# Last stage of a two-block network: reads between exponentials, reciprocals on 128 partitions, split norms, splits, loads and stores

## The edit

All edits are in `tail_stage`. ScalarE reads the products of `extra(t)` between the two exponentials of a step, not behind them. The sums of the softmax are laid out as 128 partitions x 128 values (head and tile on the partitions), not 16 x 1024; the reciprocal is taken of that, and `spread` becomes four products of 128 columns with one selector for each tile. The first two norms and the last one are applied half by GpSimd and half by VectorE. For the first batch VectorE splits the queries while GpSimd splits the keys, and their stores are issued by SyncE and ScalarE. The weights are loaded through the same two queues, ScalarE's first norm no longer waits for them, and the last pair's output is moved by both queues.

```diff
+    SHARED = [0, 1, len(NORMS) - 1]
-        sel_h = mem.sb("sel_h", [HEADS, P])
+        sel_h = mem.sb("sel_h", [P, BT, HEADS, D])
-        sums = mem.sb("sums", [HEADS, 2, L])
-        recip = mem.sb("recip", [HEADS, L])
+        sums = mem.sb("sums", [P, 2, P])
+        recip = mem.sb("recip", [P, P])
...
+        def move_head(eng, g, j):
+            seq, pair = divmod(g, PAIRS)
+            head = 2 * pair + j
+            for c in range(2):
+                row, first = 32 * (2 * j + c), BT * head + 4 * c
+                eng.dma_start(sums[first:first + 4, seq % 2, :], oT[row + D:row + VW, g % 2, :].rearrange(
+                    "o (t c) -> o t c", c=P)).then_inc(moved[g % 2], 16)
+                eng.dma_start(oTa[D * head:D * head + D, seq % 2, 512 * c:512 * c + 512],
+                              oT[row:row + D, g % 2, :]).then_inc(moved[g % 2], 16)
+
+        def store_part(eng, w, seq):
+            dram, parts_of, split, done = ((q_dram, Q_PARTS, s["split_q"], q_stored),
+                                           (k_dram, K_PARTS, s["split_k"], k_stored))[w]
+            eng.wait_ge(split, seq + 1)
+            for c, p in enumerate(parts_of):
+                eng.dma_start(dram[seq:seq + 1, :, D * c:D * c + D, :].rearrange("a h d t -> (a h) d t"),
+                              part[:, w, p, :]).then_inc(done, 16)
...
         @block.sync
-                for dst, src in ((w_in[:], W), (ld[:], lora_down), ...
+                for dst, src in weight_loads[0::2]:
                     sp.dma_start(dst, src).then_inc(s["loaded"], 16)
...
-                for j in range(2):
-                    for c in range(2):
-                        ...
+                for j in range(2 if g + 1 < ALL_PAIRS else 1):
+                    move_head(sp, g, j)
...
-            store_parts(0)
+            store_part(sp, 0, 0)
...
         @block.gpsimd
-            own.step(pool.memset(sel_h[:], 1.0))
-            ...
-            pool.wait_ge(s["loaded"], 16 * LOADS)
-            pool.tensor_scalar(lin_bias[:, 0], b_row[:], 0.5, 1.0, ALU.mult, ALU.mult).then_inc(s["halved"], 1)
...
             def norm(kind, seq):
-                for q in range(BT):
+                if n in SHARED:
+                    pool.sem_inc(s["rstd"], 1)
+                for q in range(BT // 2 if n in SHARED else BT):
                     last = pool.tensor_scalar(xn[:, k, q], x_tok[:, BT * seq + q], rstd[:, q:q + 1], shift[:, q:q + 1],
                                               ALU.mult, ALU.add)
                 last.then_inc(s["normed"], 1)
                 pool.wait_ge(s["normed"], n + 1)
+                if n in SHARED:
+                    pool.wait_ge(s["normed_v"], SHARED.index(n) + 1)
+                if n == 0:
+                    pool.wait_ge(s["loaded"], 16 * LOADS)
+                    pool.tensor_scalar(lin_bias[:, 0], b_row[:], 0.5, 1.0, ALU.mult, ALU.mult).then_inc(s["halved"], 1)
...
             norm("0", 0)
             norm("q", 0)
-            for w in range(2):
-                split(0, w)
+            split(0, 1)
+            own.step(pool.memset(sel_h[:], 0.0))
+            pool.affine_select(out=sel_h[:], in_=sel_h[:], compare_op=ALU.not_equal, fill=1.0, base=0,
+                               pattern=[[-1, BT], [-BT, HEADS], [0, D]], channel_multiplier=1).then_inc(s["sel_made"], 1)
...
         @block.scalar
+                for dst, src in weight_loads[1::2]:
+                    act.dma_start(dst, src).then_inc(s["loaded"], 16)
...
-            act.wait_ge(s["loaded"], 16 * LOADS)
             guess_rstd("0", 0)
             for half in range(2):
                 read(("turn0", half, 0))
             guess_rstd("q", 0)
+            act.wait_ge(s["loaded"], 16 * LOADS)
             for kind in ("turnq", "q", "k", "v"):
                 for half in range(2):
                     read((kind, half, 0))
+            store_part(act, 1, 0)
             for t in range(ALL):
                 seq, i = divmod(t, STEPS)
-                for j in range(2):
-                    weights(t, j)
                 unit = extra(t)
+                weights(t, 0)
                 if unit and unit[0] in ON_ACT:
                     read(unit)
+                weights(t, 1)
...
             copy_out(ALL_PAIRS - 1)
+            act.wait_ge(s["oT"], ALL_PAIRS)
+            move_head(act, ALL_PAIRS - 1, 1)
...
         @block.tensor
                 elif kind == "spread":
                     pe.wait_ge(s["recip"], seq + 1)
-                    last = pe.matmul(out, sel_h[:], recip[:, cols], start=True, stop=True)
+                    pe.wait_ge(s["sel_made"], 1)
+                    for q in tiles:
+                        last = pe.matmul(out[:, P * (q % 4):P * (q % 4) + P], sel_h[:, q].rearrange("p h d -> p (h d)"),
+                                         recip[:], start=True, stop=True)
...
         @block.vector
+            def finish_norm(kind, seq):
+                n = NORM[kind, seq]
+                v.wait_ge(s["rstd"], SHARED.index(n) + 1)
+                for q in range(BT // 2, BT):
+                    last = v.tensor_scalar(xn[:, n % 2, q], x_tok[:, BT * seq + q], rstd[:, q:q + 1], shift[:, q:q + 1],
+                                           ALU.mult, ALU.add)
+                last.then_inc(s["normed_v"], 1)
+
+            def split_queries():
+                v.wait_ge(s["read_a"], READ[PLACE["q", 1, 0] + 1][1])
+                own.step(v.tensor_copy(part[:, 0, 0, :], full[:, 0, :]))
+                own.step(v.tensor_tensor(full[:, 0, :], full[:, 0, :], part[:, 0, 0, :], ALU.subtract))
+                own.step(v.tensor_copy(part[:, 0, 1, :], full[:, 0, :]))
+                v.tensor_tensor(part[:, 0, 2, :], full[:, 0, :], part[:, 0, 1, :], ALU.subtract).then_inc(s["split_q"], 1)
...
             take(4, m1[:], d_[0:RANK, 0:C])
             v.tensor_copy(bv_wide[:], bv[:].broadcast_to([P, P])).then_inc(s["w_copied"], 1)
+            finish_norm("0", 0)
...
             stats("q", 0)
+            finish_norm("q", 0)
+            split_queries()
...
             stats("1", BATCHES - 1)
+            finish_norm("1", BATCHES - 1)
```

More of the change, by code:

```diff
@@ L1253, in tail_stage @@
         ps_o = mem.ps("ps_o", [P, 512])
-        names = ("own loaded set halved w_mm w_copied w_ready aggr guess pool_own normed biased m_mm read_v read_a xnT "
+        names = ("own loaded sel_made rstd normed_v set halved w_mm w_copied w_ready aggr guess pool_own normed biased m_mm read_v read_a xnT "
                  "split_q split_k v_ready added peak peak_copied peak_work peak_split s_mm prob pv oT recip "
@@ L1264, in tail_stage @@
         block = stack.enter_context(nc.Block())
+        def move_head(eng, g, j):
[14 more added lines that the diff above has]
+                              part[:, w, p, :]).then_inc(done, 16)
+        weight_loads = ((ld[:], lora_down), (lu[:], lora_up), (da[:], down_aux), (ua[:], up_aux), (w_in[:], W),
+                        (b_row[:], b.rearrange("(a c) -> a c", a=1).broadcast_to([P, C])),
+                        (bv[:], b_qkv[2 * C:3 * C].rearrange("(e a) -> e a", a=1)), (wp[:], w_proj),
+                        (bp_row[:], b_proj.rearrange("(a c) -> a c", a=1).broadcast_to([P, C])),
+                        (wqkv[:], w_qkv.rearrange("c (k e) -> c k e", k=3)),
+                        (bqk[:], b_qkv[0:2 * C].rearrange("(k e) -> e k", k=2)))
         @block.sync
@@ L1268, in _ @@
             with nc.allow_non_contiguous_dma(reason="one value per channel"):
[L1269 to L1274, removed]
+                for dst, src in weight_loads[0::2]:
                     sp.dma_start(dst, src).then_inc(s["loaded"], 16)
             def store_parts(seq):
[L1278 to L1283, removed]
+                for w in range(2):
+                    store_part(sp, w, seq)
             def load_pair(g):
@@ L1350, in _ @@
             pool.memset(ks[:], -1.0).then_inc(s["set"], 1)
-            own.step(pool.memset(sel_h[:], 1.0))
[L1352 to L1355, removed]
-            pool.wait_ge(s["loaded"], 16 * LOADS)
-            pool.tensor_scalar(lin_bias[:, 0], b_row[:], 0.5, 1.0, ALU.mult, ALU.mult).then_inc(s["halved"], 1)
-            pool.wait_ge(s["halved"], 1)
             def norm(kind, seq):
@@ L1379, in norm @@
                 pool.wait_ge(s["normed"], n + 1)
+                if n in SHARED:
[3 more added lines that the diff above has]
+                    pool.tensor_scalar(lin_bias[:, 0], b_row[:], 0.5, 1.0, ALU.mult, ALU.mult).then_inc(s["halved"], 1)
+                    pool.wait_ge(s["halved"], 1)
                 tok = x_tok[:, BT * seq:BT * seq + BT, :]
@@ L1434, in _ @@
         def _(act):
+            with nc.allow_non_contiguous_dma(reason="one value per channel"):
+                for dst, src in weight_loads[1::2]:
+                    act.dma_start(dst, src).then_inc(s["loaded"], 16)
             act.preload_act_table_set("natural_log_exp_and_others")
-            act.wait_ge(s["set"], 4)
```

(6 more changed lines are left out.)

## What the kernel has to compute

```python
x = x + 0.5 * moe(layernorm(x))
x = x + mamba(layernorm(x))
x = x + 0.5 * moe(layernorm(x))
x = x + 0.5 * lin(layernorm(x))      # W and up_aux @ (lora_up @ (lora_down @ down_aux)), bias b
x = x + attn(layernorm(x))
x = x + 0.5 * lin(layernorm(x))

def attn(x):                         # B, N, C = 4, 1024, 128; H, D = 16, 8
    qkv = (x @ w_qkv + b_qkv).reshape(B, N, 3, H, D)
    q, k, v = (moveaxis(qkv, 2, 0)[i] for i in range(3))
    scores = einsum("bqhd,bkhd->bhqk", q, k) * D ** -0.5
    out = einsum("bhqk,bkhd->bqhd", softmax(scores), v).reshape(B, N, C)
    return out @ w_proj + b_proj
```

## The kernel as it stood

| what | value |
|---|---|
| median of 3 runs | 2480.03 us (2470.71 to 2483.11) |
| profiled execution, its own time | 2466.52 us |
| its span in the trace | 2464.8 us |
| busy, share of the span: TensorE (PE) | 1889.5 us, 77% |
| VectorE (DVE) | 1962.0 us, 80% |
| ScalarE (ACT) | 1217.7 us, 49% |
| GpSimd (POOL) | 1073.4 us, 44% |
| start of the stage `tail` in the trace | about 1555 us |
| its first product for a maximum | 1612.26 us |
| its last maxima | about 2391 us |

### Profiler output for the unedited kernel

How to read it: one execution, slowest core, us unless ns; L and a number is a source line. 1 busy time by engine, 2 the same in 40 slices (tenths; PEclk the granted TensorE clock), 3 DMA queues, 4 the chain that set the end, 5 groups by cost and what they waited for, 6 DMA issues and landing times. The chain is left out here.

```text
span 2464.8 us, 26974 instructions
## 1 busy us (share of the span) xinstructions
PE 1889.5 (77%) x8301; PEld 665.9 (27%) x8301; DVE 1962.0 (80%) x3120; ACT 1217.7 (49%) x1716; POOL 1073.4 (44%) x956
## 2 busy tenths in 40 slices
PE   3773688888887888888865367279998998898995
PEld 3661122222222222222211367112222222221222
DVE  6336699999999999999898843288897798898972
ACT  0122555555565655555551012117774775676773
POOL 1660566666666676666662067502211301400101
PEclk9996777777778777777766589659997998998997
DMA  4123432233333322332130311210200020020000
GB/s 137 42 56 48 98 66 53 54 68 69 69 69 69 69 55 53 66 69 61 43 68 0 103 37 49 70 52 23 69 25 16 17 84 17 18 82 23 18 20 11
DMA packets 119758, 130.40 MB, mean 53 GB/s; under 512 B 33550, under 2 KB 68674, under 8 KB 119618
## 3 DMA queue, kind: packets, MB, share of 16 engines
q1 hardware_dynamic: 114498, 118.19, 20.5%
q0 software_dynamic: 5120, 10.50, 1.6%
HBM read 67.68 MB, written 24.64 MB: 37 GB/s over the span
## 5 line engine op out<-in xcount | busy, mean ns | idle before, releaser
L693 POOL TENSOR_TENSOR mamba_dBu<-mamba_u_rep,mamba_Bs 128x1024 f32<-128x1024 f32 x256 | 599.0, 2353 | 297.1 <-DVE mamba_hs L1052 218.2
L1687 DVE TENSOR_REDUCE tail_top<-tail_ps_m 128x1 f32<-128x512 f32 x1024 | 638.3, 683 | 104.1 <-PE tail_ps_m L1586 97.8
L1472 ACT ACTIVATE tail_pT<-tail_ps_s 128x1024 f32<-128x1024 f32 x512 | 505.3, 1022 | 284.6 <-PE tail_ps_s L1597 283.1
L800 ACT ACTIVATE mamba_psA<-mamba_dt_rep,mamba_aneg 128x512 f32<-128x512 f32 x512 | 349.6, 688 | 457.7 <-DVE mamba_hs L1052 456.6
L1586 PE MATMUL tail_ps_m<-tail_ks,tail_qs 48*128 48x512 bf16 x1024 | 352.6, 410 | 98.7 <-DVE tail_top L1687 52.5
L927 PE MATMUL mamba_psY<-mamba_hC,mamba_sel_y 128*64 128x512 f32 x1024 | 360.9, 794 | 63.4 <-DVE mamba_hC L1061 63.4
L1052 DVE TENSOR_TENSOR_SCAN mamba_hs<-mamba_psA,mamba_dBu 128x512 f32<-128x512 f32 x256 | 298.8, 1209 | 52.2 <-POOL mamba_dBu L693 33.0
L1052 DVE TENSOR_TENSOR_SCAN mamba_hs<-mamba_psA,mamba_state,mamba_dBu 128x512 f32<-128x512 f32 x256 | 314.3, 1270 | 30.0 <-POOL mamba_dBu L693 19.3
L1061 DVE TENSOR_TENSOR mamba_hC<-mamba_hs,mamba_psC 128x1024 f32<-128x1024 f32 x256 | 306.6, 1198 | 4.7 <-DVE mamba_hs L1052 3.3
L1597 PE MATMUL tail_ps_s<-tail_qs,tail_ks 51*128 51x512 bf16 x1024 | 306.7, 395 | 1.2 <-ACT tail_pT L1472 1.1
L1613 PE MATMUL tail_ps_o<-tail_pT,tail_v_aug 128*9 128x512 f32 x2048 | 280.6, 621 | 0.7 <-ACT tail_pT L1472 0.7
(11 more groups left out here) (274 smaller groups left out, 2093.5 us busy)
## 6 DMA issues: line engine op xcount, KB each, us to landing
mamba_Bs<-b_rows SPq DMA_DIRECT2D x32, 1024.0 KB, 10.1
mamba_dt_rep<-mamba_part SPq DMA_DIRECT2D x64, 256.0 KB, 4.6
mamba_u_rep<-mamba_part SPq DMA_DIRECT2D x64, 256.0 KB, 4.9
moe_w<-in_L_ffn_W_dram SPq DMA_DIRECT2D x16, 512.0 KB, 7.8
q_rows<-tail_part SPq DMA_DIRECT2D x24, 256.0 KB, 3.3
k_rows<-tail_part SPq DMA_DIRECT2D x24, 256.0 KB, 4.0
tail_qs<-q_rows SPq DMA_DIRECT2D x64, 96.0 KB, 2.5
tail_ks<-k_rows SPq DMA_DIRECT2D x64, 96.0 KB, 2.5
```

The source lines that it names most:

```text
L693: pool.tensor_tensor(dBu[:, g % B_RING], u_rep[:, k, 2 * h:2 * h + 2, :], Bs[:, k, p:p + 1, :].broadcast_to([P, 2, W]), ALU.mult).then_inc ...
L800: act.activation(psA[:, n % A_RING], dt_rep[:, u % 2, q], ACT.Exp, scale=aneg[:, layer(u), p, q:q + 1]).then_inc(s["dA"], 1)
L1472: act.activation(pT[:, t % 2, j, :], ps_s[:, j, :], ACT.Exp, scale=SCALE).then_inc(s["prob"], 1)
L1687: v.tensor_reduce(top[:, g % 2, j, q, c:c + 1], bank(("max", k, m)), AX.X, ALU.max).then_inc(s["read_v"], 1)
```

## On the chip

Change in run time: -2.9%.

The changed kernel takes 2406.38 us (median of 4 runs, 2394.61 to 2418.50) against 2480.07 us: a ratio of 0.9709, 95% interval 0.9654 to 0.9765. The profiled executions took 2466.52 us before and 2394.61 us after.

What follows compares the result with a forecast made beforehand. It took VectorE, busy some 93% of the loop, as the bound there. Terms 17 + 12 + 12 + 10 = 51 us, a few kept back for new waits, gave 2434 us, between 2416 and 2454 us.

Steps and rivals of the forecast that it cites:

- TensorE stands still behind them, so nearly all of it comes back: 17 us: In the loop: three of the four reciprocals, each 5.7 us shorter on VectorE, give back nearly all their time, 17 us.
- VectorE alone to be the bound of the loop: In the loop: VectorE was busy some 93% of it, and the chain runs through its maxima.
- The reads between the exponentials: In the loop: ScalarE reading extra products first saves most of 0.8 us at perhaps 15 of 36 reads, 12 us.
- The way to a slower kernel: In the loop: second exponential waits for the product; 36 steps could lose 54 us, giving 2495 us; slower by over 0.5%: 0.03.
- Ahead of the loop: Before the loop: one split goes, norms are halved and the first norm skips the weights' landing, together 12 us.
- one of two splits: Ahead of the loop: with queries and keys side by side, one split of some 6.5 us goes.
- sharing the second norm: Ahead of the loop: half the norm on VectorE saves 1.8 us, claimed for each of two norms.
- sharing the first: Ahead of the loop: half the first norm on VectorE saves 1.8 us; its wait for the weights, 2.97 us, partly goes.
- Behind the loop: After the loop everything is serial: fourth reciprocal 5.7 us, moves 2.4 us and half the last norm 1.8 us, 10 us.
- the moves on two queues: Behind the loop: four of eight move issues of 0.65 us or less go to another queue, 2.4 us.
- half the last norm: Behind the loop: half the last norm goes to VectorE, saving 1.8 us.

## Review

### Why the prediction was wrong in size and right in direction

The main cause of the gain is in the loop, 52.0 of 72.0 us of the span, and it has two parts. Putting the reciprocal back on 16 partitions made the loop 28.9 us longer; putting ScalarE's reads back behind both exponentials made it 18.6 us longer. The remaining 4.5 us are in neither run; no kernel with both put back was run, so whether they come of both together or of another of the edits is not shown.

**The step that failed most is the sentence "TensorE stands still behind them, so nearly all of it comes back: 17 us".** It priced the reciprocal by VectorE's own time, 3 x 5.7 us. That time was sized well (6.53 us became 0.94 us), but in the loop each reciprocal cost 9.6 us (28.9 / 3), 12.1 us more in all than VectorE's own 3 x 5.59 us. While VectorE worked on one of 6.53 us, it read no maxima, the three banks that the products for them go through stayed full, and TensorE waited, 5.85 us at the first:

```profile
1856.02 0.61 PE L1586 MATMUL tail_ps_m<-tail_ks,tail_qs 48*128 48x512 bf16 x1 [5.85 <-DVE tail_top L1687]
```

In the 17 us behind it the granted clock was 0.51, that is its lower level (1.2 of 2.4 GHz), and behind the second and third reciprocal 0.74 and 0.50. At that clock TensorE, not VectorE, was the bound: behind the first it was busy for 16.98 of 17 us and VectorE for 10.00. The prediction saw the stop and not what came after it. That an unbroken stop costs more than the same amount of work was shown by adding work: one VectorE operation of 5.68 us behind each reciprocal (17.0 us in all) made the loop 24.4 us longer, and seven pieces of 0.93 us in seven steps (19.5 us in all) only 13.3 us, with the clock at 0.99 to 1.00 in the 24 us behind each reciprocal, where it was on average about 0.8 behind the long operations (0.84, 0.79 and 0.83 in the 17 us). The Trainium skill, "TensorE: Matmul & The Clock Gate", section "HAM oscillation — how this bites in real kernels", describes a matmul kernel in which TensorE waits for data, the clock drops to half and the next stretch starts slow. The traces here agree, with a wait for a full ring of banks in place of one for data (with the long operation added, 6.46 us of waiting, then products of 1.90 us that otherwise take 1.05 us).

The prediction also took VectorE alone to be the bound of the loop, busy for some 93% of it. The trace of the kernel before has it busy for 702.44 of 780.20 us, 90%, and TensorE for 701.63 us, as long (stretch, us, busy us and instructions of TensorE, its weight loads, VectorE, ScalarE and GpSimd, then granted clock, DMA share, GB/s):

```profile
1612.90:2393.10 780.20, 701.63 (x4253) 174.56 (x4252) 702.44 (x1258) 516.52 (x568) 145.76 (x292) 0.93 0.12 34
```

With two engines so nearly equal, what slows TensorE for 10 to 20 us lengthens the loop too.

**The reads between the exponentials: right mechanism, too few of them counted.** A product that ScalarE reads holds its bank until the read; the prediction took 0.8 us for 15 of 36 such reads, 12 us. With the reads put back behind both exponentials, the loop lost 18.6 us. In the three pairs with four reads of keys and values each, the loss was 3.8, 4.0 and 4.0 us, about 1.0 us for one read; these twelve make 11.8 us, and the other 24 reads the remaining 6.8 us. The chain shows why: the issue time of 0.81 us ahead of a read, and the read of 0.69 us, left it. The way to a slower kernel that the prediction named, the second exponential held up by the read, did not come about: after the change the second exponential of such a step starts 0.1 us before the read's recorded end (read 1714.56 for 0.69 us, exponential 1715.15), and the chain runs on TensorE alone.

**Ahead of the loop: 5.1 us in place of 12.** The forecast was that one of two splits (of the queries and of the keys into bfloat16 parts, 6.5 us each) would go. They did run side by side, but from the second transposes, which stand ahead of the products that are split, to the first product for a maximum it was 28.53 us after 29.47 us: 0.9 us. Three things took the gain back. The keys come out of TensorE and ScalarE after the queries, so GpSimd started 7.35 us after the transposes (1574.12 to 1581.47), where it had started with the queries after 5.16 us (1582.79 to 1587.95). GpSimd's split took 7.8 us and not 6.5, while VectorE worked beside it. And ScalarE took 6.02 us to issue the six stores of the keys, where SyncE takes 3.8 us. The timelines of VectorE and of GpSimd in the changed kernel, then of GpSimd before:

```profile
1580.44 1.23 DVE L1687 TENSOR_TENSOR tail_full<-tail_full,tail_part 128x1024 f32<-128x1024 f32 x1
1581.70 1.41 DVE L1688 CAST tail_part<-tail_full 128x1024 bf16<-128x1024 f32 x1
1583.15 3.02 DVE L1689 TENSOR_TENSOR tail_part<-tail_full,tail_part 128x1024 bf16<-128x1024 f32 x1
```

```profile
1581.47 1.10 POOL L1404 CAST tail_part<-tail_full 128x1024 bf16<-128x1024 f32 x1 [5.05 <-ACT tail_full L1482]
1582.64 2.44 POOL L1405 TENSOR_TENSOR tail_full<-tail_full,tail_part 128x1024 f32<-128x1024 f32 x1
1585.15 1.91 POOL L1406 CAST tail_part<-tail_full 128x1024 bf16<-128x1024 f32 x1
1587.14 2.12 POOL L1407 TENSOR_TENSOR tail_part<-tail_full,tail_part 128x1024 bf16<-128x1024 f32 x1
...
1589.30 6.02 ACTq L1284 DMA_DIRECT2D k_rows<-tail_part  x6
```

```profile
1594.43 1.04 POOL L1391 CAST tail_part<-tail_full 128x1024 bf16<-128x1024 f32 x1
1595.55 2.12 POOL L1392 TENSOR_TENSOR tail_full<-tail_full,tail_part 128x1024 f32<-128x1024 f32 x1
1597.73 1.04 POOL L1393 CAST tail_part<-tail_full 128x1024 bf16<-128x1024 f32 x1
```

VectorE's last subtraction begins while GpSimd's first one runs and takes 3.02 us, where its first, which writes float32 and not bfloat16, took 1.23; GpSimd's cast begins within that one and takes 1.91 us, where it took 1.04. In the four variants of the changed kernel these operations take the same times to 0.01 us. Each looks as if it began its work when the other engine's operation ended (GpSimd's at 1585.08, VectorE's at 1586.17). The Trainium skill, "SBUF — State Buffer", section "Who interferes with whom", says that a VectorE instruction with two inputs in SBUF contends with a GpSimd instruction that reads SBUF, and that what they share is an exclusive lock. These rows agree. The other 4.2 us of the gain lie ahead of the second transposes. Of these, sharing the second norm gave about 1.4 us (3.71 us from the shift to the transposes became 2.35 us) and not 1.8; sharing the first shows no gain of its own, since TensorE now goes from the weights' own products straight to its transposes (1561.28 for 0.79 us, then 1561.86). None of this was tried by itself; it is read from the two traces.

**Behind the loop: right in the sum, and partly by luck.** 10 us were forecast and 10.4 us measured, of which the reciprocal was 5.9 us by the run with it put back. But the moves on two queues gave about 1.1 us and not 2.4 (from the last copy's end to the first product of `spread`, 13.0 us became 6.3 us, and 5.6 us of that are the reciprocal's own), and half the last norm gave 1.3 us and not 1.8 (from its statistics to the transposes, 6.26 us became 4.93 us). What made up for it was in no term: two sets of products took less time, the projection 2.53 us after 3.73 and the linear layer 3.16 us after 3.65, at a granted clock of 0.72 and 0.60 where it had been 0.50 in both.

**The untouched part ahead of the stage** was 4.5 us shorter in the trace. It varies from run to run, since the first read of maxima stood between 1603 and 1620 us in the changed kernel and the four variants of it; it is no effect of the change.

### What to carry to other kernels

An operation that holds up TensorE is worth more than its own time if TensorE then comes back at the lower clock: look at the granted clock of the 10 to 20 us behind the wait before sizing the gain, and not only at the wait. Work that must be done in such a loop is cheaper in pieces that the buffers can bridge: here 19.5 us in pieces cost 13.3 us, and 17.0 us in three lumps cost 24.4 us. Before two engines share a piece of work, ask when the later half's input arrives and whether the two run as fast together as alone.

### What the runs showed of the hardware

- The time of a reciprocal on VectorE goes by the values on one partition: 6.53 us for 16 x 1024, 5.68 us for 16 x 896, 0.93 us for 16 x 128 and 0.94 us for 128 x 128.
- The clock came back at different times after stops of about the same length. In the kernel before, stops of 5.85, 6.32 and 6.45 us were followed by 17 us at 0.51, 0.74 and 0.50; with the long operation added to the changed kernel, stops of 6.46, 5.63 and 6.46 us by 17 us at 0.84, 0.79 and 0.83. The clock ahead of the stop does not decide it alone: ahead of the third stop it was 1.00 in both kernels. The products that follow differ, by the layout of the sums; that they decide is not shown, and the cause stays open. The third one with the long operation (columns as in the row of the whole loop above):

```profile
2248.00:2265.00 17.00, 16.27 (x97) 5.27 (x97) 14.20 (x25) 9.15 (x10) 0.00 (x0) 0.83 0.09 27
```

- ScalarE's queue took 6.02 us to issue the six stores of the keys, 256 KB each, and SyncE's queue 3.80 us for the six of the queries in the same trace; for the small moves at the end it was 0.71 us against 0.61 us an issue.
